# LSTM windows and two residual layer norms: x added to the staged h by accumulating DMA transfers

## The edit

x_res now holds only the first round's 16 batches. GpSimd's and VectorE's additions are gone; VectorE writes the last h of size 4 into hT. In round 0 TensorE transposes x_res and hT into the same bank with accumulation. For rounds 1 to 3 SyncE stages hT into res, and GpSimd then issues a DMA transfer that reads x from DRAM and adds it to res.

```diff
-        x_res = at("x_res", 96, [P, B, T])
+        x_res = at("x_res", 96, [P, Q * GB, T])
...
-        def sums_ready(eng):
-            eng.wait_ge(early_sum, 8)
+        def hidden_ready(eng):
             for w in win[4]:
-                eng.wait_ge(w.h_ready.sem, w.h_ready.at(0, 4 * PAIRS[4]))
+                eng.wait_ge(w.h_full, 4 * PAIRS[4])
...
-            sp.dma_start(x_res[:, :, :], xT_d).then_inc(xres_in, 16)
+            sp.dma_start(x_res[:, :, :], xT_d[:, 0:Q * GB, :]).then_inc(xres_in, 16)
             def stage(it, q):
                 sp.dma_start(res[:, q, :].rearrange("p (b t) -> p b t", b=GB),
-                             x_res[:, batches(it, q), :]).then_inc(res_in[q], 16)
+                             hT[:, batches(it, q), :]).then_inc(h_staged[q], 16)
...
-            pool.wait_ge(xres_in, 16)
-            for s in range(2):
-                f = win[3][s].h_ready
-                pool.wait_ge(f.sem, f.at(0, 3 * PAIRS[3]))
-            with pool.Fori(0, 8) as it:
-                def early(buf):
-                    return buf[:, bass.ds(it * 8, 8), :].rearrange("p b (w j) -> p b w j", j=4)[:, :, :, 0:3]
-                nc.gpsimd.tensor_tensor(early(x_res), early(x_res), early(hT), ALU.add).then_inc(early_sum, 1)
+            def add_x(it, q):
+                pool.wait_ge(h_staged[q], it * 16)
+                pool.dma_start(res[:, q, :].rearrange("p (b t) -> p b t", b=GB), xT_d[:, batches(it, q), :],
+                               accum_op=ALU.add).then_inc(res_in[q], 16)
+            with pool.Fori(1, ITERS) as it:
+                for q in range(Q):
+                    add_x(it, q)
...
                 for k in range(GB):
-                    last = nc.tensor.transpose(bank[q][:, k * P:(k + 1) * P],
-                                               x_res[:, q * GB + k, :] if first else
-                                               res[:, q, k * P:(k + 1) * P], ident[:, :])
+                    cols = slice(k * P, (k + 1) * P)
+                    parts = (x_res[:, q * GB + k, :], hT[:, q * GB + k, :]) if first else (res[:, q, cols],)
+                    for part, data in enumerate(parts):
+                        last = nc.tensor.matmul(bank[q][:, cols], data, ident[:, :], start=part == 0,
+                                                stop=part == len(parts) - 1, is_transpose=True)
                 last.then_inc(res_t_done, 1)
...
             def h_places(p, it, j, s):
-                if j == p - 1 and p < 4:
+                if j == p - 1:
                     return windows_bt(hT, p, it, s, j), windows(h_hi, p, it, s, j), windows(h_lo, p, it, s, j)
...
                 if p == 4 and j == 3:
-                    dve.wait_ge(xres_in, 16)
-                    x_at = windows_bt(x_res, p, it, s, j)
-                    V.tensor_tensor(x_at, x_at, full, ALU.add).then_inc(w.h_ready.sem, 1)
+                    V.sem_inc(w.h_ready.sem, 1)
                     return
```

More of the change, by code:

```diff
@@ L175, in build @@
         win = {p: [CellFlags(f"p{p}s{s}", 1, 1) for s in range(2)] for p in WIN}
-        xres_in, early_sum = sem("xres_in"), sem("early_sum")
+        xres_in = sem("xres_in")
+        h_staged = [sem(f"h_staged{q}") for q in range(Q)]
         res_in = [sem(f"res_in{q}") for q in range(Q)]
@@ L284, in save @@
                              x1s[:, q, :].rearrange("p (b d) -> p b d", b=GB)).then_inc(x1_saved[q], 16)
-            sums_ready(sp)
+            hidden_ready(sp)
             for q in range(Q):
@@ L521, in norm_round @@
                 first_product(it, 1)
-            sums_ready(pe)
+            pe.wait_ge(xres_in, 16)
+            hidden_ready(pe)
             for q in range(Q):
```

## The program it belongs to

```python
# x: (64, 128, 128); T = D = H = 128
h = relu(einsum('ts,bsh->bth', adj, x @ Wg0 + bg0))
h = relu(einsum('ts,bsh->bth', adj, h @ Wg1 + bg1))
for p in range(1, 5):                       # window sizes 1, 2, 3, 4
    nw = T // p
    wins = h[:, :nw * p, :].reshape(B * nw, p, H)
    last = lstm_last(Wih[p-1], Whh[p-1], bih[p-1], bhh[p-1], wins)
    h = h.at[:, arange(nw) * p + (p - 1), :].set(last.reshape(B, nw, H))
x1 = layernorm(x + h)
agg = einsum('nm,bmd->bnd', A_hat, x1)      # A_hat from adj and its degrees
g = relu(batchnorm(agg @ W1.T + b1, g1, be1))
out = batchnorm(g @ W2.T + b2, g2, be2)
result = layernorm(x1 + out)
```

## Where the time went without the edit

| | |
|---|---|
| measured time | 476.55 us (476.37 to 478.08) |
| profiled execution, span | 473.7 us |
| PE, DVE, ACT, POOL busy | 434.9, 369.1, 298.2, 33.0 us |
| POOL, L332 `x_res<-x_res,hT` | x8, 18.4 us |
| DVE, L917 `x_res<-x_res,hbuf` | x4, 1078 to 1179 ns each |
| `res<-x_res`, queue of SyncE | x12, 256 KB each, 2.4 us to landing |
| `x_res<-xT_dram`, queue of SyncE | x1, 4096 KB, 12.3 us to landing |

### Profiler output for the unedited kernel

How to read it: one execution, slowest core, us unless ns; L and a number is a source line. 1 busy time by engine, 2 the same in 40 slices (tenths; PEclk the granted TensorE clock), 3 DMA queues, 4 the chain that set the end, 5 groups by cost and what they waited for, 6 DMA issues and landing times.

```text
span 473.7 us, 6953 instructions
## 1 busy us (share of the span) xinstructions
PE 434.9 (92%) x2234; PEld 343.7 (73%) x2234; DVE 369.1 (78%) x717; ACT 298.2 (63%) x530; POOL 33.0 (7%) x28
## 2 busy tenths in 40 slices
PE   8988989986999999999999779999879999999991
PEld 8977979865777787888888557787676655544761
DVE  4598887876688888888887998786677876688786
ACT  2545556563666676666666316766448888792895
POOL 0820000000000000000000780000000000000000
PEclk9999999999999999999999989999999999999997
DMA  8230200008000000000000000000044421000044
GB/s 309 82 91 1 89 0 0 0 0 356 0 1 0 0 0 0 2 1 1 0 0 0 1 0 0 2 0 0 2 155 179 166 77 46 0 0 1 19 160 179
DMA packets 9383, 22.73 MB, mean 48 GB/s; under 512 B 1168, under 2 KB 1168, under 8 KB 9104
## 3 DMA queue, kind: packets, MB, share of 16 engines
q1 hardware_dynamic: 9216, 22.18, 12.5%
q10 hardware_dynamic: 144, 0.26, 0.2%
HBM read 10.90 MB, written 4.19 MB: 32 GB/s over the span
## 4 chain that ended last, share of the span: by engine, by line
PE 51%; DVE 23%; ACT 15%; issue 8%; DMA 1%; DVEq 1%; ACTq 0%
PE bank L349 12%; PE bank L353 12%; PE bank L350 12%; PE bank L541 6%; PE bank L358 3%; PE bank L498 3%; ACT x1s L675 2%; ACT x L745 2%; DVE h_hi L826 2%; DVE h_lo L830 2%; PE bank L484 2%; DVE cell L813 2%; ACT gg L584 2%; DVE hT L822 2%; DVE lnst L1063 1%
## 5 line engine op out<-in xcount | busy, mean ns | idle before, releaser
L642 ACT ACTIVATE gg<-cell 128x512 f32<-128x512 f32 (+1 forms) x50 | 30.7, 614 | 73.1 <-DVE cell L894 44.3
L349 PE MATMUL bank<-h_hi,lw_lo 128*128 (+2 forms) x182 | 70.1, 385 | 5.2 <-DVE h_lo L830 3.5
L350 PE MATMUL bank<-h_hi,lw_hi 128*128 (+2 forms) x182 | 69.4, 381 | 0.0
L353 PE MATMUL bank<-h_lo,lw_hi 128*128 (+2 forms) x182 | 69.3, 381 | 0.0
L349 PE MATMUL bank<-hs_hi,lw_lo 128*128 128x512 f32 (+1 forms) x128 | 50.2, 392 | 5.2 <-DVE hs_hi L919 5.2
L353 PE MATMUL bank<-hs_lo,lw_hi 128*128 128x512 f32 (+1 forms) x128 | 51.1, 399 | 3.3 <-DVE hs_lo L921 3.3
L584 ACT ACTIVATE gi<-bank,lbias 128x512 f32<-128x512 f32 (+1 forms) x66 | 44.1, 668 | 10.4 <-PE bank L353 10.4
L350 PE MATMUL bank<-hs_hi,lw_hi 128*128 128x512 f32 (+1 forms) x128 | 49.3, 385 | 0.0
L584 ACT ACTIVATE go<-bank,lbias 128x512 f32<-128x512 f32 (+1 forms) x66 | 44.7, 677 | 0.0
L584 ACT ACTIVATE gg<-bank,lbias 128x512 f32<-128x512 f32 (+1 forms) x66 | 44.4, 673 | 0.0
L349 PEld LDWEIGHTS bank<-h_hi,lw_lo 128*128 128x128 f32 x182 | 34.2, 188 | 13.2 <-DVE h_lo L830 3.7
(11 more groups left out here) (111 smaller groups left out, 841.8 us busy)
## 6 DMA issues: line engine op xcount, KB each, us to landing
x_res<-xT_dram SPq DMA_DIRECT2D x1, 4096.0 KB, 12.3
x<-x1s SPq DMA_DIRECT2D x16, 256.0 KB, 2.3
out_dram<-x SPq DMA_DIRECT2D x16, 256.0 KB, 2.0
xt_in<-xT_dram SPq DMA_DIRECT2D x15, 256.0 KB, 3.4
res<-x_res SPq DMA_DIRECT2D x12, 256.0 KB, 2.4
lw_raw<-lw_dram SPq DMA_DIRECT2D x1, 1792.0 KB, 9.1
mats<-mats_dram SPq DMA_DIRECT2D x1, 384.0 KB, 5.3
xt_in<-xT_dram ACTq DMA_DIRECT2D x1, 256.0 KB, 3.9
```

What stands on the lines that cost most here:

```text
L349: nc.tensor.matmul(out, lw_lo[:, wk, cols], hi, start=start, stop=False)
L350: nc.tensor.matmul(out, lw_hi[:, wk, cols], hi, start=False, stop=False)
L353: return nc.tensor.matmul(out, lw_hi[:, wk, cols], lo, start=False, stop=stop)
L642: nc.scalar.activation(gg[:, s, 0:n], cell[:, s, 0:n], ACT.Tanh).then_inc(w.tanh_ready, 1)
```

## On the chip

Change in run time: -0.59%.

The kernel after took 475.57 us (median), the kernel before 478.94 us in the runs beside it: ratio 0.9941, 95% interval 0.9922 to 0.996. By the ratio that is 2.8 us faster; the two medians lie 3.4 us apart. The forecast was 469.0 us, from 476.55 us for the kernel before, the median of three runs.

The account below looks back on a forecast made before the run. TensorE was taken to set the pace in the window recurrences, held up by VectorE beside GpSimd's additions. Sum: 476.55 - 9 - 0.4 + 2.6 = 469.7; it said 469.0 us, range 463.5 to 473.5.

Parts of the forecast that it names:

- GpSimd's additions held VectorE, and through it TensorE: Window recurrences of size 4: GpSimd's eight additions lengthen VectorE's instructions, so TensorE loses 9.1 us; gain put at 9 us.
- a bubble: Window recurrences: part of TensorE's 9.1 us loss comes from the change of window size anyway; gain put at 9 us.
- the end of the windows: Recurrence end and first round: 1.08 us addition gone, strided h write 1.07 instead of 0.69 us, doubled transposes; about -0.4 us.
- the term for the accumulating transfers: Rounds 2 and 3: a second, serial transfer per group makes TensorE 1 to 2 us late in each; cost 2 to 3 us.
- a plain one: Second transfer of a group: plain transfer of that size takes 2.4 us; with issue and read-modify-write, 3.5 to 4.5 us expected.
- the round whose staging has more room: First staging, for round 1: has more room than those of rounds 2 and 3; no lateness was counted.
- strongest way to the other side: Rounds 1 to 3: accumulating transfers take some 7 us, one after the other, 5 us lost per round; 482 us; slower 0.04.

## Review

### Why the prediction was wrong

**The cause of the measured outcome.** The kernel became only 2.8 us faster (478.94 to 475.57 us, ratio 0.9941), where 7.5 us were forecast, because the accumulating transfers give back 8.0 us of what the removed additions gain. The forecast had put them at 2.6 us. With the twelve transfers alone taken out of the kernel after, it took 468.05 us, and the stretch from the first transposes to the end fell from 139.9 to 131.9 us. The gain is there in full: size 4's windows went from 79.2 to 67.8 us. A part of the distance between 469.0 and 475.57 us is no effect of the change: the forecast stood on 476.55 us for the kernel before, which took 478.94 us in the runs beside the kernel after.

**Right: GpSimd's additions held VectorE, and through it TensorE.** The prediction put this at 9 us, from 47 matmuls in 19 us at a pace that should have taken 9.9 us. With GpSimd's additions alone taken out of the kernel before, its windows of size 4 were 10.4 us shorter and its time 468.75 us, some 9 us less. The deduction from 9.1 to 9 for a bubble was not needed: without the additions TensorE was busy for 19 us of 19 and issued 86 matmuls. The Trainium skill (SBUF — State Buffer, "Who interferes with whom") says that VectorE and GpSimd share a pair of SBUF ports under an exclusive lock, where a VectorE instruction with two SBUF inputs contends with a GpSimd instruction that reads SBUF, and where a cast can contend too. By that rule, the trace agrees: beside additions of 2.07 to 2.44 us on GpSimd, VectorE's casts and two-input instructions took 2.10 to 2.48 us, one of them 1.63 us, in place of 0.43 to 0.69 us.

**Right: the end of the windows.** The prediction said -0.4 us for VectorE's additions gone, the strided write and the doubled transposes. Measured: 1.0 us gained in the windows, 0.7 us lost up to round 1's first tile, in which round 0's doubled transposes lie.

**Wrong: the term for the accumulating transfers, 2 to 3 us, measured 8.0 us.** The second transfer was to make TensorE 1 to 2 us late for group 0's tile in each of two rounds. That step was nearly right; it failed in holding these two waits to be the whole cost. The table sets the kernel after against the same kernel without any x added in rounds 1 to 3, in us between starts of transposes: from round 0's first to round 1's last, from there to round 2's groups 2 and 3, and from these to round 3's. The last three columns divide what was lost by where TensorE fell behind.

| round | after | without x added | lost | group 0 late | group 1 later still | behind group 1 |
|---|---|---|---|---|---|---|
| 1 | 13.97 | 13.14 | 0.8 | 0.0 | 0.8 | 0.0 |
| 2 | 15.24 | 11.99 | 3.3 | 2.3 | 0.9 | 0.0 |
| 3 | 16.80 | 12.88 | 3.9 | 2.0 | 0.9 | 1.0 |

Group 0's two waits are 4.3 us of the 8.0; the other 3.7 us stood at nothing in the sum.

- *The wait.* It allowed 2.5 us for staging and 3.5 to 4.5 us for the second transfer. With group 0's transfer alone, 3.0 us pass from the staging's issue to GpSimd's start (349.04 to 352.04 us), since GpSimd starts only when the staging has landed, and 4.3 us from there to TensorE (356.32 us). The tile comes 7.28 us after the staging, against 5.07 us before: 2.2 us late. So the transfer itself was within the forecast; what exceeded it is the hand-over to GpSimd, 3.0 us in place of 2.5. The 2.4 us that the prediction took for a plain one is the time from SBUF to SBUF; plain loads of 256 KB from DRAM took 3.4 us in the median, on SyncE's queue in the kernel before and on GpSimd's in the kernel with plain copies. Plain copies brought the tile after 5.88 us, so 1.4 us of the lateness goes with the accumulation. While TensorE waits, the DMA engines are busy 0.90 of the time and move 140 GB/s; with plain copies 0.89 and 288 GB/s.
- *A second group.* Group 1's tile lands after group 0's, later than TensorE can use it: in round 2 of the kernel after TensorE waited 2.30 us and then 0.72 us more. The prediction saw that TensorE takes the groups in order, but counted only the first wait of a round, and nothing for the round whose staging has more room. That one lost 0.8 us to group 1 as well.
- *The clock.* With group 0's transfer alone there is no second wait, and yet a round lost 3.9 us, not 2.2: TensorE had stood idle for 2.1 us, and the granted clock then read 0.60 and 0.50 (1.2 GHz is 0.50) for some 3.7 us, in which the round lost 1.6 us more. In the kernel after itself the clock falls in round 3, to 0.71 and 0.57 behind the wait; the last 1.0 us of the table lie there, and the 0.9 us before them, of which only 0.34 us is a wait for group 1's transfer. In round 2 the clock stayed at 1.00, though TensorE had waited 2.30 us. The Trainium skill (TensorE: Matmul & The Clock Gate, "Part 1: The HAM clock gate") tells of this gate, half the rate for an array that has been idle and the full rate for a busy one; the rows just named agree with its two levels.

The prediction's strongest way to the other side, a transfer of 7 us with the four of a round one after the other and 5 us lost in each of three rounds, was half right. The transfers landed after 6.5 us in the median, but TensorE had the first of round 2 4.2 us after GpSimd began on it, and groups 2 and 3 are read late enough.

**What bears the cost is when the tile is read, not the traffic.** With the transfers of groups 2 and 3 alone kept, six of 5.1 us, the stretch from the first transposes to the end was 131.9 us, the same as with none. In a kernel with group 0's transfer alone the same stretch lost nearly all, 7.8 of 8.0 us; that one group does as much harm as four is partly chance, since the low clock there takes the place of group 1's wait. Each of these two kernels was run once.

The Trainium skill (DMA: Bandwidth & Descriptors, "Anatomy of one DMA — SWDGE (gpsimd) path") fits 2.0 us plus the bytes at 436 GB/s to one transfer from GpSimd. An estimate from that page for 256 KB is 2.6 us. The runs lie above it: 3.4 us for plain copies (median, up to four in flight; the fastest took 2.8 us), 4.3 us for an accumulating one alone among GpSimd's, and 6.5 us for the twelve of the kernel after. The same page ("SWDGE vs HWDGE vs iDMA") says that accumulation during a transfer is to be had from GpSimd's queue only; no run here tried another.

**Still open.** How far the longer issue on GpSimd (0.86 us for the one alone, 0.54 us for a plain one) and how far the halved rate makes the 1.4 us of the first wait was not separated. Why the clock fell behind a wait of 2.1 us and not behind one of 2.3 us is open too. The kernel after was profiled once, so how often its clock falls, and with it how firm the 8.0 us are, isn't shown; by the measured times the twelve transfers cost 6.5 us (difference of the two ratios) to 7.5 us (475.57 - 468.05).

### To carry to other kernels

A transfer that replaces an engine's addition is free only if its tile is read late enough: take the lead from the first transfer's issue to the first read, and compare it with both transfers in series plus the step of the issuing engine between them (here 7.3 us against a lead of 5.1). Groups with a lead of 11 us took it at no cost. Ask it of every group that is read early, not of the first alone. A wait of 2 us on TensorE can cost more than 2 us, since the clock can fall behind it (1.6 us more here, in each of two rounds of the kernel with group 0's transfer alone), so price a stall of TensorE with that; and before you compare two spans, compare the stretches that the edit can't reach.

### What the runs showed of the hardware

- An accumulating transfer of 256 KB from DRAM into SBUF landed 4.3 us after its issue when it was GpSimd's only one, and after 3.9 to 8.0 us (median 6.5) with four in flight; plain ones from the same queue took 3.4 us in the median. Beside the same saves the DMA engines' busy share was the same and the rate half (140 against 288 GB/s); the profile counts 144 packets for an accumulating transfer and 80 for a plain one.
- With group 0's transfer alone, the granted clock fell to 0.50 within 4 us of an idle stretch of 2.1 us on TensorE; behind a wait of 2.3 us in the kernel after it stayed at 1.00.
- GpSimd was busy 0.9 us for each accumulating issue and 0.54 us for a plain one.
- The start of size 4's windows scatters between 263.3 and 268.1 us over the eight profiles, while the stretches behind repeat to 0.1 us in the kernel before. The five that start at 266.9 us or later go with a lower TensorE clock between 120 and 130 us: 0.70 to 0.78 in the kernel after and four of the others, one of them the kernel before without GpSimd's additions; 1.00 in both profiles of the kernel before, and in the kernel after without any x added, which starts size 4 at 263.34 us.
